# GpSimd's first fills wait for VectorE's signs and first sort keys in a graph network

**Trace summary.** The page is one execution under the profiler, slowest core; times in us unless marked ns, Lnnn a source line. Parts: engine busy times, 40 slices in busy tenths (PEclk is TensorE's granted clock), DMA queues, the critical chain, the costliest instruction groups (busy, mean ns, idle before and its releaser), DMA issues. The chain is left out here.

```text
span 8538.4 us, 118059 instructions
## 1 busy us (share of the span) xinstructions
PE 6438.4 (75%) x32272; PEld 5436.1 (64%) x32272; DVE 3680.6 (43%) x10459; ACT 2514.4 (29%) x6486; POOL 6174.1 (72%) x6503
## 2 busy tenths in 40 slices
PE   3577777777777777888878777777877778778786
PEld 2577776777677776777756656555656556556564
DVE  8655545555455554333333333333333333333334
ACT  1344444444444443444421111111111111111112
POOL 1577777777777777777757777777777777777774
PEclk7555555555555555555568888888888888888887
DMA  3233333333333333333322222222222222222223
GB/s 93 48 63 63 63 63 63 63 63 63 62 63 63 63 62 64 82 82 82 82 68 78 80 78 78 80 78 78 79 79 78 79 78 78 80 78 78 79 78 94
DMA packets 463591, 624.36 MB, mean 73 GB/s; under 512 B 229122, under 2 KB 305544, under 8 KB 462742
## 3 DMA queue, kind: packets, MB, share of 16 engines
q0 software_dynamic: 206848, 429.00, 21.9%
q1 hardware_dynamic: 218074, 172.14, 8.4%
q10 hardware_dynamic: 38332, 19.47, 0.8%
HBM read 594.22 MB, written 25.90 MB: 73 GB/s over the span
## 5 line engine op out<-in xcount | busy, mean ns | idle before, releaser
L412 POOL DMA_INDIRECT at_rows_all<-hv,dst_i x3232 | 3059.8, 947 | 1226.0 <-issue 971.2
L1313 POOL DMA_INDIRECT co_h_src<-h,co_src_i x3232 | 3059.6, 947 | 1047.4 <-issue 956.8
L745 PE MATMUL at_ps_agg<-at_shares_uw,at_rows_all 128*128 128x80 f32 x6464 | 1564.9, 422 | 976.4 <-DVE at_shares_uw L537 975.0
L745 PEld LDWEIGHTS at_ps_agg<-at_shares_uw,at_rows_all 128*128 128x128 f32 x6464 | 1414.7, 323 | 1115.7 <-DVE at_shares_uw L537 1099.9
L1369 DVE TENSOR_TENSOR co_msg<-co_ps_f,co_h_src 128x512 f32<-128x512 f32 x808 | 558.8, 692 | 2651.4 <-issue 1410.0
L1418 PE MATMUL co_ps_agg<-co_share,co_msg 128*128 128x64 f32 x6464 | 975.6, 300 | 835.6 <-DVE co_msg L1369 834.8
L1441 ACT ACTIVATE co_hid<-co_ps_hid,co_b_sb 128x512 f32<-128x512 f32 x808 | 555.0, 687 | 3487.8 <-PE co_ps_hid L1395 3487.8
L848 ACT ACTIVATE at_ps_z<-at_shares_uw,at_rows_all 128x80 f32<-128x80 f32 x3232 | 873.8, 316 | 2270.2 <-DMA at_rows_all<-hv,dst_i 1746.1
L747 PE MATMUL at_ps_agg<-at_shares_uw,at_ones 128*128 128x80 f32 x6464 | 1501.5, 412 | 0.0
L1418 PEld LDWEIGHTS co_ps_agg<-co_share,co_msg 128*128 128x128 f32 x6464 | 885.4, 212 | 943.5 <-DVE co_msg L1369 492.9
L1403 PEld LDWEIGHTS co_ps_f<-co_w_sb,co_hid 128*128 128x128 f32 x6464 | 1197.1, 231 | 430.3 <-issue 368.0
(11 more groups left out here) (160 smaller groups left out, 3049.4 us busy)
## 6 DMA issues: line engine op xcount, KB each, us to landing
co_at<-in_attr SPq DMA_DIRECT2D x404, 256.0 KB
at_rows_all<-hv,dst_i POOLq DMA_INDIRECT x3232
co_h_src<-h,co_src_i POOLq DMA_INDIRECT x3232
at_shares_uw<-u_d SPq DMA_DIRECT2D x808, 40.0 KB, 2.9
hv<-at_rows_all ACTq DMA_DIRECT2D x14, 458.5 KB, 5.6
at_rows_all<-in_xT SPq DMA_DIRECT2D x14, 448.0 KB, 4.5
at_keys<-in_x SPq DMA_DIRECT2D x14, 448.0 KB
x<-at_sign_row ACTq DMA_DIRECT2D x14, 448.0 KB, 3.1
```

The costliest lines, as they stand in the source:

```text
L412: pool.indirect_dma_start(rows[j][:, t, :], None, hv[:, :], bass.IndirectOffsetOnAxis(e["dst_i"][:, n * UNIT + t:n * UNIT + t + 1], 0)).th ...
L745: nc.tensor.matmul(sums_of[q][:, 0], rows[j][:, t, 0:D], share[q][:, t, :], start=t == 0, stop=t == UNIT - 1)
L1313: pool.indirect_dma_start(h_src[q][:, t, :], None, h1[:, :], bass.IndirectOffsetOnAxis(src_i[q][:, t:t + 1], 0)).then_inc(gathered[2 * q + ...
```

**Old kernel.**

| what | before |
|---|---|
| time, median of 3 runs | 8541.55 us |
| the profiled execution's own time | 8540.12 us |
| its span | 8538.4 us |
| PE busy | 6438.4 us (75%) |
| GpSimd (POOL) busy | 6174.1 us (72%) |
| VectorE (DVE) busy | 3680.6 us (43%) |
| ScalarE (ACT) busy | 2514.4 us (29%) |
| mean granted TensorE clock | 0.688 |

**Task.**

```python
def layer0(x, edges, kernel, kernel_attention):      # attention
    src, dst = edges[:, 0], edges[:, 1]
    h = x @ kernel
    logits = leaky_relu((concat([h[src], h[dst]]) @ kernel_attention)[:, 0], 0.2)
    scores = exp(clip(logits, -2.0, 2.0))
    alpha = scores / segment_sum(scores, src)[src]
    return segment_sum(h[dst] * alpha[:, None], src)

def layer1(x, src, dst, edge_weight, edge_attr, W_f1, b_f1, W_f2, b_f2, W_in, W_out, b_out, W_lin, b_lin):
    C = 0.5 * (cos(edge_weight * (pi / 10.0)) + 1.0)
    Wf = (tanh(edge_attr @ W_f1 + b_f1) @ W_f2 + b_f2) * C[:, None]
    agg = segment_sum((x @ W_in)[src] * Wf, dst)
    return tanh(agg @ W_out + b_out) @ W_lin + b_lin

x = layernorm(x + layer0(x, ...))
x = layernorm(x + layer1(x, ...))
```

**Change tried.** GpSimd's program gets two waits. It fills `ones` and the two row buffers only when `signs_ready` has reached 2 (VectorE has extracted the bits and made signs of them), and it fills `acc` only when `sorting` has reached 4 (VectorE has built the sort keys in three steps and done the first exchange). Nothing else differs.

```diff
             pool.iota(lane_i[:], [[0, 1]], base=0, channel_multiplier=1).then_inc(pool_set, 1)
+            pool.wait_ge(signs_ready, 2)
             pool.memset(ones[:], 1.0)
             pool.memset(hv_rows[0], 1.0)
             pool.memset(hv_rows[1], 1.0).then_inc(pool_set, 1)
+            pool.wait_ge(sorting, 4)
             pool.memset(acc[:], 0.0).then_inc(pool_set, 1)
```

**Estimate beforehand.** The prediction took the serial chain of VectorE's sign tables, attention-column copy and first sort, then the gathers, to bound the kernel: 8541.55 - 20.2 = about 8521.4 us, between 8517.5 and 8528.

**After the run.** About level: a run takes 0.23% less time than it did.

| | before | after |
|---|---|---|
| time, median | 8542.21 us (8540.04 to 8545.23, 12 runs) | 8522.82 us (8520.51 to 8527.29, 12 runs) |
| span of the profiled execution | 8538.4 us | 8521.4 us |
| VectorE busy | 3680.6 us | 3656.6 us |
| GpSimd busy | 6174.1 us | 6178.0 us |

The ratio is 0.9977, with a 95% interval from 0.9968 to 0.9986: 8542.21 - 8522.82 = 19.4 us less, which is 0.23%. The gain is clear of noise; by the interval it lies between 0.14% and 0.32%, so whether it is more than 0.2% stays open.

The account below looks back on a forecast made before the run.

Parts of the forecast that it names:

- the mechanism: Start of the kernel: GpSimd's 21.14 us fill of acc holds up VectorE's eight bit extractions, 23.35 us, shifting everything behind them.
- 0.80 for a gain of more than 0.2%: Whole kernel: chance given to faster by over 0.2%, against 0.17 for within 0.2% and 0.03 for slower.
- the copy of the attention columns: VectorE before the sort: waits for TensorE's small product at 9.08 us, starts near 9.15 instead of 29.33 us, 20.2 us less.
- The step to the end: From first sort through the gathers to the end: the 20.2 us gained at the start passes whole to the kernel's time.
- The two ways to lose it: Start of the kernel: late projections on TensorE, or the acc fill beside the sort's exchanges, could give the 20.2 us back.
- a late start of the projections: TensorE before the sort's first transpose: projection needs the delayed row fills; 16.71 us of idle time covers a late start.
- the fill was expected to pass the sort's exchanges: First sort: the 21.14 us acc fill only writes, so it and the 0.69 us exchanges pass each other; otherwise about 8543 us.
- The eight extractions were put at 1.6 us: VectorE's sign tables at the start: with GpSimd silent, eight bit extractions take about 1.6 us instead of 23.35 us.

**Why the prediction was right.**

**The main cause.** GpSimd's fill of acc, one instruction of 21.14 us, held up VectorE's integer tensor_scalar operations from SBUF to SBUF, and in the kernel before it began in the middle of the eight bit extractions that come ahead of the sort. Two of them, which the record starts within 0.1 us of each other, lasted until the fill ended, the longer one 21,099 ns. With the fill held back until after the first exchange they take 1.17 us together, and the kernel takes 8522.82 us instead of 8542.21 us. Two runs show that it is the fill: with only the wait in front of the acc fill the kernel took the same 8522.82 us, and with the acc fill done twice in the old order it took 8563.37 us, 22.2 us more than the kernel before, with VectorE held through the second fill as through the first. So the prediction had the mechanism right. Its 0.80 for a gain of more than 0.2% is neither borne out nor refuted: the medians give 0.23%, the interval 0.14% to 0.32%.

**The gain was sized by the next wait, not by the fill.** The prediction took the copy of the attention columns to start near 9.15 us instead of 29.33 us, because TensorE's small product would be waited for next. It started at 9.15 us. The extractions alone became 23.35 - 1.17 = 22.2 us shorter, but only 20.2 us come back, since VectorE now arrives early and waits 2.04 us for TensorE. For the same reason the wait in front of the small fills (ones and the row buffers) adds nothing: without it the extractions take 2.53 us instead of 1.17 us and VectorE still waits 0.64 us for the product.

**The step to the end.** The prediction let the 20.2 us pass whole through the rest of the program, since nothing is gathered before the first sort. The first gather came 20.2 us earlier, and the medians differ by 19.4 us (by 18.4 us against the larger set of runs of the kernel before). What is missing lies within the noise: single runs of one kernel differ by 5 to 7 us. The opposite shift behaves alike: the doubled fill put the first gather back by 20.9 us and the end by 22.2 us. From the first gather to the end the profiled executions took 8270.3 us before the change, 8273.5 us after it and 8272.7 us with the doubled fill; over all six profiled kernels they lie between 8269.6 and 8276.1 us, in no order of the shift.

**The two ways to lose it.** The first was a late start of the projections, which TensorE does in front of the sort's first transpose; TensorE's idle time of 16.71 us there was expected to cover it, and 13.05 us of it were left. The second was the fill of acc: the fill was expected to pass the sort's exchanges, which have two inputs in SBUF, because it only writes. They kept 0.69 us beside it. No row showed this when it was predicted; that the reading makes the difference is borne out by one run: with half of acc made by a copy that reads SBUF, the exchanges passed the fill of the first half at 0.69 us, one of them stood 11.12 us beside the copy, and the kernel took 8532.94 us. The Trainium skill, SBUF — State Buffer, section "Who interferes with whom", says that a VectorE instruction with two SBUF inputs contends with a GpSimd instruction that reads SBUF and not with one that only writes it; these traces agree, with 11.12 and 0.69 us.

**Why the fill had to wait for the key steps too.** With the fill of acc started right behind the signs the kernel took 8540.45 us, ratio 0.9999 to before: the signs were quick, and the first key step, 0.52 us by itself, stood 19.28 us, while a copy from PSUM (0.16 us) and two memsets (0.24 us each) passed within the same fill. So the exclusion goes by the kind of the operation, and not by the start of the program. All that stood beside a fill were tensor_scalar operations on int32; no run puts a float tensor_scalar, or an int32 operation with two inputs, beside the fill of acc, so how far the element type is part of it stays open. By the Trainium skill, SBUF — State Buffer, section "Who interferes with whom", VectorE contends with GpSimd in its modes that use two ports, which a tensor_scalar can enter, and whoever issues first has the shared ports for the whole instruction. The trace agrees on the second point with the 19.28 us; in which mode an operation ran no trace shows, and that these tensor_scalar operations stood is only in keeping with the first.

**Where the estimate was rough.** The eight extractions were put at 1.6 us, eight times the shortest one, and took 1.17 us: each lasts some 218 ns, which would be 1.74 us one behind the other, so they overlap. That lies in front of a wait and changes nothing.

**What to carry to other kernels.**

When an instruction's longest duration is a hundred times its shortest, look at what the other engines did in the same interval; here the longest extraction (21.10 us) matched one GpSimd fill (21.14 us). A long GpSimd instruction has to be placed beside VectorE work of a kind that passes it, and moving it away from one blocked operation is worth nothing if it lands on the next of the same kind. Size the gain by the wait that comes next on the blocked engine, and move the long instruction to where the engine that runs it still has a long enough wait behind it (213.5 us here).

**What was not expected of the hardware.**

GpSimd seems to wait as well. With the second half of acc copied from the first, GpSimd's copy of 128x12544 begins in the record at 24.06 us, when an exchange had begun at 24.05 us; it took 11.17 us where the fill of the same size took 10.56 us, 0.61 us more, which is close to the 0.69 us of an exchange. A copy alone was not timed, so it may also be a little slower than a fill.

And two fills queued one behind the other do not keep VectorE out in one piece. With acc filled twice in the kernel before, the second fill began at 26.90 us, and VectorE's timeline from 27 us shows that only two of the eight extractions were left for it (the count is behind the operation's shapes):

```profile
26.91 21.17 DVE L648 TENSOR_SCALAR at_keys<-at_place_i 128x128 int32<-128x128 int32 x2
```

From 5.82 us there had been four: two went through as the first fill ended, and the other two stood through the second.
